# Combine of the second expert layer with results as weights and unweighted one-hot rows moving

## What was changed

The turned one-hot rows are no longer weighted. A block of slots is turned by products with `disp` as weights and `mix` moving: the unit matrix, and beside it the token's eight probabilities, once as a high and once as a low part (144 columns, fp32r). So each turned block also brings, for each slot, the probabilities of its token; VectorE picks the slot's own with `slotof` and sums them up (`wslot`). The experts' results are multiplied by that weight as they leave PSUM and are split into `yhi` and `ylo`. The combine takes these as weights and 512 columns of one-hot rows moving, two products for each block and sequence. Its sum is features by tokens, so ScalarE copies it out (`qT`) and TensorE turns it back. The first two blocks are turned during the routing, and GpSimd's `wdisp` is gone. The softmax of sequence 0 moves up into the second cross-attention.

```diff
-DPT_AT = {2: (0, 1), 3: (2, 3), 4: (4,), 5: (5, 6), 6: (7, 8), 7: (9,)}
-COMB_AT = (YT_AT, [max(6, it) for it in YT_AT])
+MIX = P + 2 * E1
+DPT_ORDER = [(0, 0), (0, 1), (1, 0), (0, 2), (1, 1), (1, 2), (0, 3), (1, 3), (0, 4), (1, 4)]
+DPT_EARLY = 2
...
-        ndp, nyt = B * NY * S, B * SLOTS
-        dpT = region_a[:, 0:ndp].rearrange("p (b k t) -> p b k t", b=B, k=NY)
+        ndp, nyt = B * NY * TPB * MIX, B * SLOTS
+        dpT = nc.alloc_sbuf_tensor_at("dpT", [P, B, NY, TPB, MIX], F32R, offset=offset_a)
         yT = region_a[:, ndp:ndp + nyt].rearrange("p (b n) -> p b n", b=B)
-        y1 = region_a[:, ndp + nyt:ndp + 2 * nyt].rearrange("p (b k d) -> p b k d", b=B, k=NY)
+        yhi = nc.alloc_sbuf_tensor_at("yhi", [P, B, NY, D], F32R, offset=offset_a + 4 * (ndp + nyt))
+        ylo = nc.alloc_sbuf_tensor_at("ylo", [P, B, NY, D], F32R, offset=offset_a + 4 * (ndp + 2 * nyt))
...
+            pool.tensor_copy(mix[:, :, 0:P], ident.rearrange("p (one c) -> p one c", one=1).broadcast_to([P, NT, P])).then_inc(s.mix, 1)
...
-            pool.wait_ge(s.disp, rows_made(1, TPB - 1, 1))
-            pool.wait_ge(s.b_prob, B)
-            pool.wait_ge(s.pv, 2 * NPAIR)
-            for j in range(NT):
-                pool.tensor_tensor(
-                    wdisp[:, j, :, :], disp[:, j, :, :],
-                    coef[:, j, :].rearrange("p (e one) -> p e one", one=1).broadcast_to([P, E1, CAP]),
-                    ALU.mult).then_inc(s.wdisp, 1)
-
...
+                    if (l, i) == (1, NT + 1):
+                        router_exp(0)
...
-                        if i == 9:
-                            router_exp(0)
...
+            def turned_slots(n):
+                b, k = DPT_ORDER[n]
+                act.wait_ge(s.dpT, n + 1)
+                act.copy(dpT[:, b, k, :, :].rearrange("p (m j) c -> p m (j c)", m=2), banks[:, 0:2, 0:2 * MIX]).then_inc(s.dpT_ready, 1)
             dispatched(0, (0, 1))
+            turned_slots(0)
             dispatched(1, (0,))
+            turned_slots(1)
             for it in range(E1):
                 for c in (2, 3):
                     act.wait_ge(s.h_mm, 2 * it + 2)
...
                 last.then_inc(s.h_act, 1)
                 if it == 0:
                     dispatched(1, (1,))
-                for n in DPT_AT.get(it, ()):
-                    act.wait_ge(s.dpT, n + 1)
-                    act.copy(dpT[:, n // NY, n % NY, :], bank[n % 2][:, :]).then_inc(s.dpT_ready, 1)
+                turned_slots(it + DPT_EARLY)
+            for b in range(B):
+                act.wait_ge(s.comb, b + 1)
+                act.copy(qT[:, b, :], bank[6 + b][:, :]).then_inc(s.out_T, 1)
...
+            def coef_parts(b):
+                tb = slice(b * TPB, (b + 1) * TPB)
+                dve.wait_ge(s.b_prob, b + 1)
+                dve.tensor_copy(mix[:, tb, P:P + E1], coef[:, tb, :]).then_inc(s.c_hi, 1)
+                dve.wait_ge(s.c_hi, b + 1)
+                dve.tensor_tensor(mix[:, tb, P + E1:MIX], coef[:, tb, :], mix[:, tb, P:P + E1], ALU.subtract).then_inc(s.c_lo, 1)
+            def slot_weight(n):
+                b, k = DPT_ORDER[n]
+                dve.wait_ge(s.dpT_ready, n + 1)
+                if n >= 2:
+                    dve.wait_ge(s.w_slot, n - 1)
+                dve.tensor_tensor(wpart[:, n % 2, :, :], dpT[:, b, k, :, P:MIX],
+                                  wk("slotof", k * 2 * E1, 2 * E1).rearrange("p (one e) -> p one e", one=1).broadcast_to([P, TPB, 2 * E1]),
+                                  ALU.mult).then_inc(s.w_part, 1)
+                dve.wait_ge(s.w_part, n + 1)
+                dve.tensor_reduce(wslot[:, b, k:k + 1], wpart[:, n % 2, :, :].rearrange("p j e -> p (j e)"), AX.X, ALU.add).then_inc(s.w_slot, 1)
+            def weighted_rows(k):
+                dve.wait_ge(s.yt, k + 1)
+                for b in range(B):
+                    dve.wait_ge(s.w_slot, DPT_ORDER.index((b, k)) + 1)
+                    dve.tensor_scalar(yhi[:, b, k, :], bank[5][:, b * D:(b + 1) * D], wslot[:, b, k:k + 1], None, ALU.mult).then_inc(s.y_hi, 1)
+                    dve.wait_ge(s.y_hi, B * k + b + 1)
+                    dve.scalar_tensor_tensor(out=ylo[:, b, k, :], in0=bank[5][:, b * D:(b + 1) * D], scalar=wslot[:, b, k:k + 1],
+                                             in1=yhi[:, b, k, :], op0=ALU.mult, op1=ALU.subtract).then_inc(s.y_lo, 1)
...
+                            softmax_all(0)
+                            coef_parts(0)
...
-            softmax_all(0)
             softmax_all(1)
+            coef_parts(1)
+            for n in range(DPT_EARLY):
+                slot_weight(n)
             for it in range(E1 + 2):
                 if it < E1:
                     dve.wait_ge(s.h_mm, 2 * it + 1)
...
                         last = dve.tensor_scalar(h1[:, it % 2, c, :], bank[2][:, c * B * CAP:(c + 1) * B * CAP],
                                                  wk("b1", it * C1 + c, 1), 0.0, ALU.add, ALU.max)
                     last.then_inc(s.h_dve, 1)
+                if 1 <= it <= E1:
+                    slot_weight(it - 1 + DPT_EARLY)
                 for k in range(NY):
                     if YT_AT[k] == it:
-                        dve.wait_ge(s.yt, k + 1)
-                        dve.tensor_copy(y1[:, :, k, :], bank[5][:, 0:B * D].rearrange("p (b d) -> p b d", b=B)).then_inc(s.yt_ready, 1)
+                        weighted_rows(k)
                 if 1 <= it <= E1:
                     e = it - 1
                     dve.wait_ge(s.y_mm, e + 1)
                     dve.tensor_scalar(yT[:, :, e * CAP:(e + 1) * CAP], bank[4][:, 0:B * CAP].rearrange("p (b c) -> p b c", b=B),
                                       wk("b2", e, 1), None, ALU.add).then_inc(s.y_ready, 1)
             for b in range(B):
-                dve.wait_ge(s.comb, b + 1)
+                dve.wait_ge(s.out_rows, b + 1)
                 xs = X[:, b * TPB:(b + 1) * TPB, :].rearrange("p j d -> p (j d)")
-                dve.tensor_tensor(xs, xs, bank[6 + b][:, :], ALU.add).then_inc(s.final, 1)
+                dve.tensor_tensor(xs, xs, bank[b][:, :], ALU.add).then_inc(s.final, 1)
         @block.tensor
...
                         if j == TPB - 1:
                             last.then_inc(s.xd, 1)
+            def turn_slots(n):
+                b, k = DPT_ORDER[n]
+                if n == 0:
+                    pe.wait_ge(s.mix, 1)
+                else:
+                    pe.wait_ge(s.dpT_ready, n)
+                pe.wait_ge(s.c_lo, b + 1)
+                for j in range(TPB):
+                    t = b * TPB + j
+                    last = mm(bank[j // 2][:, (j % 2) * MIX:(j % 2 + 1) * MIX],
+                              disp[:, t, :, :].rearrange("p e c -> p (e c)")[:, k * P:(k + 1) * P], mix[:, t, :])
+                last.then_inc(s.dpT, 1)
+            def combine(b, k):
+                pe.wait_ge(s.dpT_ready, DPT_ORDER.index((b, k)) + 1)
+                for y, ready in ((yhi, s.y_hi), (ylo, s.y_lo)):
+                    pe.wait_ge(ready, B * k + b + 1)
+                    last = mm(bank[6 + b][:, :].rearrange("p (j t) -> p j t", j=TPB), y[:, b, k, :], dpT[:, b, k, :, 0:P],
+                              start=(k == 0 and y is yhi), stop=(k == NY - 1 and y is ylo))
+                if k == NY - 1:
+                    last.then_inc(s.comb, 1)
             warm(FILL_ROUTING[0], bank[5])
             ln(LN_F1, 1, 2 * NPAIR)
             ln(LN_F1E, 1)
...
             warm(FILL_ROUTING[2], bank[6])
             positions(1)
             dispatch(0, (3, TPB))
-            dispatch(1, (0, TPB), (0,))
+            dispatch(1, (0, 2), (0,))
+            pe.wait_ge(s.xd_ready, 2)
+            turn_slots(0)
+            dispatch(1, (2, TPB), (0,))
+            turn_slots(1)
             dispatch(1, (0, 2), (1,))
             pe.wait_ge(s.ffn1_in, 16)
             for it in range(E1 + 2):
...
                     if it == 0:
                         dispatch(1, (2, TPB), (1,))
-                for n in DPT_AT.get(it, ()):
-                    b, k = n // NY, n % NY
-                    if n >= 2:
-                        pe.wait_ge(s.dpT_ready, n - 1)
-                    pe.wait_ge(s.wdisp, (b + 1) * TPB)
-                    for j in range(TPB):
-                        w = wdisp[:, b * TPB + j, :, :].rearrange("p e c -> p (e c)")
-                        last = pe.transpose(bank[n % 2][:, j * P:(j + 1) * P], w[:, k * P:(k + 1) * P], ident)
-                    last.then_inc(s.dpT, 1)
+                if it < E1:
+                    turn_slots(it + DPT_EARLY)
                 for k in range(NY):
                     if YT_AT[k] == it:
                         pe.wait_ge(s.y_ready, it - 1)
                         if k:
-                            pe.wait_ge(s.yt_ready, k)
+                            pe.wait_ge(s.y_lo, B * k)
                         for b in range(B):
                             last = pe.transpose(bank[5][:, b * D:(b + 1) * D], yT[:, b, k * P:(k + 1) * P], ident)
```

(33 more changed lines are left out.)

## The program it belongs to

```python
capacity = int(T / E * CAP_FACTOR)                       # 80
probs = jax.nn.softmax(x @ Wr, axis=-1)
topk_probs, topk_experts = jax.lax.top_k(probs, K)       # K = 2
e_flat, p_flat = topk_experts.reshape(B, S), topk_probs.reshape(B, S)
onehot = jax.nn.one_hot(e_flat, E, dtype=jnp.int32)
pos_all = jnp.cumsum(onehot, axis=1) - onehot
pos = jnp.take_along_axis(pos_all, e_flat[..., None], axis=-1)[..., 0]
keep = pos < capacity
buf = buf.at[e_flat, b_idx, pos_c].add(x_rep * keep[..., None])
h = jax.nn.relu(jnp.einsum('ebnc,ech->ebnh', buf, W1) + b1[:, None, None, :])
y = jnp.einsum('ebnh,ehc->ebnc', h, W2) + b2[:, None, None, :]
y_tok = y[e_flat, b_idx, pos_c] * keep[..., None] * p_flat[..., None]
out = y_tok.reshape(B, T, K, C).sum(axis=2)
```

## Baseline

| what | value |
|---|---|
| median of 3 runs | 286.35 us |
| the profiled execution's own time | 286.91 us |
| its span in the profile | 285.1 us |
| TensorE busy | 262.4 us (92%) |
| VectorE busy | 180.8 us (63%) |
| ScalarE busy | 139.1 us (49%) |
| GpSimd busy | 59.9 us (21%) |
| granted TensorE clock, share of full speed | 0.999 |

### Its profile

The page is one execution under the profiler, slowest core; times in us unless marked ns, Lnnn a source line. Parts: engine busy times, 40 slices in busy tenths (PEclk is TensorE's granted clock), DMA queues, the critical chain, the costliest instruction groups (busy, mean ns, idle before and its releaser), DMA issues.

```text
span 285.1 us, 5532 instructions
## 1 busy us (share of the span) xinstructions
PE 262.4 (92%) x2111; PEld 204.0 (72%) x2116; DVE 180.8 (63%) x511; ACT 139.1 (49%) x273; POOL 59.9 (21%) x76
## 2 busy tenths in 40 slices
PE   7899989889999999999999999698889898989994
PEld 2589986646656797888878888366455565889983
DVE  5457769998684656666654638867867759833322
ACT  2643515757775563253643474256677733344210
POOL 1635792015911001000000000101100014290000
PEclk9999999999999999999999999999999999999999
DMA  6890008100000000000000002910000000000002
GB/s 200 312 375 14 1 2 253 46 0 2 2 1 2 0 2 0 2 1 0 0 2 0 3 0 74 442 76 0 2 0 2 2 0 3 0 1 2 0 2 74
DMA packets 4106, 13.57 MB, mean 48 GB/s; under 512 B 240, under 2 KB 2304, under 8 KB 3696
## 3 DMA queue, kind: packets, MB, share of 16 engines
q1 hardware_dynamic: 2832, 10.48, 9.9%
q0 software_dynamic: 1248, 2.73, 3.2%
HBM read 12.69 MB, written 0.52 MB: 46 GB/s over the span
## 4 chain that ended last, share of the span: by engine, by line
PE 70%; DVE 13%; ACT 6%; issue 5%; DMA 2%; POOL 2%; POOLq 0%; SPq 0%; DVEq 0%; ACTq 0%
PE banks L1181 62%; PE banks L1439 4%; DVE rowmax L1032 3%; DVE region_c L1040 3%; PE banks L1199 2%; DMA early_sb<-in_early 2%; PE banks L1686 2%; POOL region_c L432 1%; DVE disp L976 1%; DVE stats L733 1%; ACT L657 1%; DVE X L1112 1%; ACT nT L458 1%; POOL region_a L361 1%; DVE amax L990 1%
## 5 line engine op out<-in xcount | busy, mean ns | idle before, releaser
L1181 PE MATMUL banks<-region_a 128*128 128x128 f32 (+3 forms) x316 | 41.4, 281 | 1.0 <-DVE region_a L1166 0.5
L1181 PEld LDWEIGHTS banks<-region_a 128*128 128x128 f32 x316 | 38.7, 191 | 3.3 <-issue 1.2
L657 ACT ACTIVATE region_a<-banks 128x512 f32<-128x512 f32 x32 | 19.0, 598 | 40.8 <-PE banks L1181 40.7
L1094 DVE TENSOR_TENSOR region_a<-banks,region_a 128x512 f32<-128x512 f32 x32 | 22.0, 688 | 22.9 <-ACT region_a L657 22.6
L1181 PEld LDWEIGHTS banks<-region_b,region_a 128*128 128x128 f32 x256 | 30.9, 192 | 1.9 <-issue 0.5
L1181 PE MATMUL banks<-region_b,region_a 128*128 128x128 f32 x256 | 31.3, 275 | 0.0
L1439 PE MATMUL banks<-early_sb,region_c 128*128 128x128 f32 (+1 forms) x160 | 24.8, 282 | 4.6 <-ACT region_c L575 1.7
L1181 PE MATMUL banks<-xhi,whi 128*128 128x512 f32 x64 | 27.5, 430 | 0.4 <-DVE region_a L1094 0.2
L1032 DVE TENSOR_REDUCE rowmax<-banks 128x16 f32<-128x1232 f32 x16 | 22.9, 1434 | 6.8 <-PE banks L1181 6.8
L1439 PEld LDWEIGHTS banks<-early_sb,region_c 128*128 128x128 f32 (+1 forms) x160 | 16.8, 138 | 12.6 <-issue 3.2
L1181 PE MATMUL banks<-xlo,whi 128*128 128x512 f32 x64 | 25.3, 395 | 0.0
(11 more groups left out here) (180 smaller groups left out, 445.8 us busy)
## 6 DMA issues: line engine op xcount, KB each, us to landing
region_e<-in_ffn SPq DMA_DIRECT2D x1, 4096.0 KB, 13.4
region_b<-in_ffn SPq DMA_DIRECT2D x1, 3072.0 KB, 11.4
whi<-in_ffn POOLq DMA_DIRECT2D x1, 2048.0 KB, 8.7
work_sb<-in_work SPq DMA_DIRECT2D x1, 1305.0 KB, 8.7
X<-in_x SPq DMA_DIRECT2D x2, 256.0 KB, 3.1
out<-X SPq DMA_DIRECT2D x2, 256.0 KB, 2.4
early_sb<-in_early SPq DMA_DIRECT2D x1, 448.5 KB, 5.8
padmask_sb<-in_padmask POOLq DMA_DIRECT2D x1, 384.0 KB, 3.8
```

What stands on the lines that cost most here:

```text
L657: act.activation(gact[:, u % 2, :], bank[2 * (u % 2)][:, :], ACT.Silu).then_inc(s.act, 1)
L1094: dve.tensor_tensor(hid[:, i % 2, c, :], bank[2 * (u % 2) + 1][:, :], gact[:, u % 2, :], ALU.mult).then_inc(s.hid, 1)
L1181: return pe.matmul(o, lhsT=l, rhs=r, start=start, stop=stop, **kw)
```

## On the chip

New time over old: 0.991, so faster.

The changed kernel took 283.99 us, the median of 4 runs (283.33 to 284.45); the kernel before took 286.49 us (4 runs, 286.31 to 286.75). The ratio is 0.991 (95% interval 0.9887 to 0.9933): 2.5 us faster, with the forecast at 4.3.

A forecast was written before the change was run, and what follows sets the result against it. TensorE was taken to set the pace, busy 22.50 of 22.60 us in the expert loop. Minus 4.1, minus 0.9, plus 0.7 made about minus 4.3: 282.1 us, between 280.4 and 286.9.

The forecast's parts named there:

- The combine's saving: Expert loop ahead of the last block: 7.8 us of float32 products replaced by 3.8 us of fp32r ones, minus 4.1 us.
- the old price: Combine's 40 float32 products, recorded as 80 halves: 9.8 us in all, some 7.8 us ahead of the last block.
- the new price: Sixteen fp32r combine products of 512 columns, taken as started 0.23 us apart: 3.8 us.
- The turns and the waits: Expert loop: TensorE's 0.9 us of waiting for GpSimd's weighted rows goes, minus 0.9; a turn costs as much as before.
- the turns' price: Turns as fp32r products of 144 columns: 0.11 us each, an estimate, as much as a turn before.
- TensorE's waits for the weighted results: At the combine: TensorE waits for the weighted results, which now come later, plus 0.3 us.
- Narrow fp32r products at the price of float32 ones: Turns: 144-column fp32r products cost two float32 halves of 0.12 us, adding 5.2 us, ending at 287.3 us; chance of slower 0.21.
- The routing gives back what the shorter loop gains: Routing: copies and waits of eight turns moved there give back the 0.9 us by which the loop is shorter.
- The end: Last block: fewer products, but four dependent VectorE operations, a ScalarE copy and a second turn, plus 0.4 us.

## Afterwards

### Why the prediction was right, and where it missed

The main cause of the gain is that TensorE, which paces the expert loop, has less to do there: the loop fell from 32.64 to 26.79 us. The largest part is the form of the combine. With the old form put back alone, the loop took 30.19 us, 3.41 us more, and the kernel 284.99 us instead of 283.28. The rest of the loop's fall, 32.64 to 30.19 us, came with the other parts of the change: TensorE no longer waits for GpSimd's weighting, and two blocks are turned ahead of the loop.

- **The combine's saving, forecast at 4.1 us in the loop, was 3.4 us.** The mechanism was right: 64 float32 halves of 128 columns give way to 16 fp32r products of 512. The mis-sized term is the old price. It was taken from the busy time of the group (9.8 us for 80 halves, 0.123 each), and the starts lie 0.112 us apart; the new price, 0.235 us, was taken from starts and was right. The number type alone would have saved next to nothing, by an estimate from the turns: four fp32r products of 128 columns for each part, high and low, are eight at about 0.11 us, 0.9 us for a block and sequence, as much as the eight halves before, where two products of 512 columns take 0.47. No run had that form.

  The Trainium skill, in "TensorE: Matmul & The Clock Gate", section "LDWEIGHTS (loading the stationary operand)", puts a weight load, in nanoseconds, at its columns divided by 1.2, which makes an estimate of 107 ns for 128 columns. The traces fit it within rows of float32 halves (0.112 us apart) and of fp32r turns (0.11 us), but not for bf16: ten bf16 products of 8 columns, each with new weights of 128 columns, take 0.40 us together in the kernel before.

```profile
233.25 0.41 PEld L1181 LDWEIGHTS banks<-selh,half_sb 128*128 128x128 bf16 x10
233.36 0.40 PE L1181 MATMUL banks<-selh,half_sb 128*128 128x8 bf16 x10
```

- **The turns and the waits, forecast at 0.9 us of idle time and nothing from the turns' price, gave 2.45 us in the loop** (32.64 to 30.19 us, the latter with the old combine put back), of which 0.83 are handed back in the routing. The turns' price was right: 0.11 us for one. Eight turns fewer in the loop are 0.9 us. The mis-sized term is the wait. The 0.92 us is what the profile calls idle; by starts the wait for GpSimd cost more, as the kernel before shows:

```profile
248.05 3.53 PE L1181 MATMUL banks<-region_d,region_e 128*128 128x160 f32 x24
252.50 1.09 PE L1686 MATMUL banks<-early_sb,region_c 128*128 128x128 f32 x8 [0.92 <-POOL region_c L432]
253.43 2.34 PE L1181 MATMUL banks<-region_d,region_e 128*128 128x160 f32 x16
255.60 1.04 PE L1686 MATMUL banks<-early_sb,region_c 128*128 128x128 f32 x8
```

  Sixteen halves of 160 columns with no wait behind them take 2.17 us, 0.136 each, so 24 would take 3.26; they took 4.45, and 1.19 us is the wait. A wait for VectorE's first activations, 0.13 us of idle time, cost 0.3 us by starts (0.44 us from the last product of the dispatch to the next, where 0.15 is usual); the first turn of the loop fills it now. These three make 2.4 us. That the wait for GpSimd is gone is read from the traces; no run put the weighting back alone. Nor did one put the softmax of sequence 0 back to its place; the stretch ahead of the slots took 242.81 us before and 242.95 after.
- **TensorE's waits for the weighted results, forecast at 0.3 us, did not come.** In the loop its only wait for VectorE is the 0.48 us that the kernel before has too, and ahead of the last block it waited 0.54 us instead of 0.52.
- **Narrow fp32r products at the price of float32 ones, the strongest case for a slower kernel, did not come true.** Four products of 144 columns took 0.40 to 0.51 us, where two halves of 0.12 us each would have made 0.96.
- **The routing gives back what the shorter loop gains: right.** With all ten turns in the loop the kernel took 283.4 us against 283.28: the routing was 0.83 us shorter and the loop 0.98 us longer.
- **The end, forecast at 0.4 us longer, is the step that failed.** To the last addition it became 0.73 us longer: four VectorE operations of 0.35 us (two for each sequence, the second waiting for the first), a ScalarE copy and a turn back stand where one copy of 0.42 us stood. And the store behind it became 1.37 us longer in the profiled execution, which the prediction did not have at all. An instruction fetch fell among the packets of the last stores. Moving VectorE's program on by 24 tiny instructions moved that fetch to 266.3 us, took the longest landing from 3.4 to 2.6 us and the kernel from 283.28 to 282.35 us. So the extra VectorE instructions of the change (704 records against 652, semaphore and register instructions counted) bring the fetch into the final stores. Without it the last stretch is still 3.0 us against 2.7 before; the two stores are issued 0.6 us apart instead of 0.9, and whether that is the reason was not tested.

Up to the last addition the changed kernel's trace is 4.17 us ahead of the old one, close to the forecast 4.3. That closeness is luck in part: the combine's saving came out 0.7 us under its term and that of the turns and waits 0.7 us over (1.6 us, what the routing handed back taken off, against 0.9), and the end was 0.3 us dearer while the 0.3 us of waits stayed away. The store takes most of the missing rest back. What is left, the spans' 2.8 us against the medians' 2.5 us, is within what executions of one kernel differ (283.33 to 284.45 us). Measured again, six runs of the changed kernel beside 17 of the kernel before, the two took 283.28 and 286.61 us, a gain of 3.3 us. The ranges of the changed kernel overlap (283.15 to 284.31 us there), and why the medians differ by 0.7 us is not known.

### What to carry to other kernels

Where TensorE sets the pace, make the operand that has few columns the weights and let 512 columns move; price both forms by the distance between starts in the timeline, never by the busy time of a group. What such a form needs behind it (a split, a copy, a turn back) was free within the loop, where VectorE had idle time, and cost in full behind the last block (0.7 us).
Where fp32r products follow float32 ones, the starts shift by about 0.1 us. Eight float32 halves of 160 columns ahead of it take 0.98 us (256.08 to 257.06 us in the changed kernel) where they take 1.09 ahead of float32 products (275.82 to 276.91 us in the kernel before), and the four wide fp32r products behind them take 1.07 us where four at 0.235 us would take 0.94. The sum is 2.05 us against 2.03, so this change of kind costs about nothing here.
